# Turning the gated values of a mixture-of-experts layer by VectorE and through memory

### What is the reference?

```python
# 8 experts, 2 for each row, D = 256, F = 512
scores = einsum('bsd,ed->bse', x, Wg)
topk_scores, topk_idx = top_k(scores, 2)
probs = softmax(topk_scores)
h1 = einsum('bsd,efd->bsef', x, W1)
h2 = einsum('bsd,efd->bsef', x, W2)
hidden = silu(h1) * h2
expert_out = einsum('bsef,edf->bsed', hidden, W3)
out = sum over the two experts of probs * expert_out
```

### What does the change do?

TensorE's transposes and ScalarE's copy of them go, except for the last tile. VectorE transposes the 32x32 blocks of `hid` into `hidB`. SyncE stores `hidB` to a buffer in memory (256 KB, one transfer), waits for it to land, and loads it back into `raw` in four transfers, which move the 32-row groups across partitions. ScalarE copies `raw` into `hidT` in another order of columns; W3's rows are permuted to match. W3 of a tile now follows two tiles behind W1 and W2, not one. The tile loads move from SyncE's queue to ScalarE's, three tiles ahead, between the silu and the copy. Row numbers (`ids`, `pair_id`) have four places instead of two.

```diff
+            def hidden_out(j):                       # SyncE
+                sp.wait_ge(hidB_ready, j.n + 1)
+                sp.dma_start(hid_rows[j.place], hidB[:, j.slot, :]).then_inc(hid_stored, 16)
+            def hidden_in(j):
+                sp.wait_ge(hid_stored, 16 * j.n + 16)
                 for q in range(4):
+                    sp.dma_start(raw[32 * q:32 * q + 32, j.place, :].rearrange("q (i x) -> q i x", i=4),
+                                 hid_rows[j.place, :, P * q:P * (q + 1)].rearrange("(i q) x -> q i x", i=4)
+                                 ).then_inc(raw_loaded[j.place], 16)
...
+                for n in range(4, 8):
+                    hidden_in(t[n - 1])
+                    hidden_out(t[n])
...
+            def load_tile(j):                        # ScalarE, was SyncE
+                row = act.value_load(row_i[0:1, ds(j.n, 1)], min_val=0, max_val=E * REGION - P)
+                for q in range(4):
+                    act.dma_start(xs[32 * q:32 * q + 32, j.slot, :, :],
+                                 expert_in[ds(row, P), C // 4 * q:C // 4 * (q + 1)].rearrange("(i r) k -> r i k", i=4)
+                                 ).then_inc(xs_loaded[j.slot], 16)
+                act.dma_start(ids[:, j.place, :], expert_in[ds(row, P), C:C + 2]).then_inc(xs_loaded[j.slot], 16)
+            def side_by_side(j):
+                act.wait_ge(raw_loaded[j.place], 64 * j.quarter + 64)
+                nc.scalar.copy(hidT[:, j.slot, :].rearrange("p (c i r) -> p i c r", i=4, c=FJ),
+                               raw[:, j.place, :].rearrange("p (i c r) -> p i c r", i=4, c=FJ)).then_inc(hidT_ready, 1)
...
-            def turn(j, last):
+            def turn(j, last, done, coming):
                 silu(j)
+                if coming is not None:
+                    act.wait_ge(xsT_ready, j.n + 2)
+                    load_tile(coming)
                 if last is not None:
-                    transposed_hidden(last)
-                    result(last)
+                    side_by_side(last)
+                if done is not None:
+                    result(done)
...
+                    turn(t[n], t[n - 1], t[n - 2], t[n + 3])
...
+            def hidden_turned(j):                    # VectorE
+                dve.wait_ge(hid_ready, j.n + 1)
+                ge(dve, hid_stored, 16 * j.n - 16)
+                V.transpose(hidB[:, j.slot, :], hid[:, j.slot, :]).then_inc(hidB_ready, 1)
+            def step(j, coming):
...
+                    rows_turned(coming)
+                    gated(j, False)
+                    hidden_turned(j)
+                    pairs_of(j)
...
-            def ffn(j, e, prev, e_prev):             # TensorE
+            def ffn(j, e, done, e_done):
                 pe.wait_ge(xsT_ready, j.n + 1)
                 up(j, e, w1, 0, up_ready, sil_ready)
-                    turn_hidden(prev)
                 up(j, e, w2, 2, gt_ready, hid_ready)
-                if prev is not None:
-                    down(prev, e_prev)
+                if done is not None:
+                    down(done, e_done)
...
+                    ffn(t[n], known[n], t[n - 2], known[n - 2])
...
+            turn_hidden(tile(NT - 1))
+            down(tile(NT - 2), known[NT - 2])
+            down(tile(NT - 1), known[NT - 1])
...
-        ("W3", g["L0_ffn_W3"].transpose(0, 2, 1)),
+        ("W3", by_groups(g["L0_ffn_W3"].transpose(0, 2, 1))),
```

More of the change, by code:

```diff
@@ L88, in __init__ @@
         self.n, self.half, self.slot = n, half, slot
+class Tile:
+    def __init__(self, n, half, slot, quarter, place):
+        self.n, self.half, self.slot, self.quarter, self.place = n, half, slot, quarter, place
 def pair(i):
@@ L98, in around, with tiles_of, tile @@
     return [Batch(2 * i + k, i + k // 2, k % 2) for k in range(2, 6)]
-def six(i):
-    return [Batch(4 * i + k, 2 * i + k // 2, k % 2) for k in range(3, 9)]
+def tiles_of(i):
+    return {k: Tile(4 * i + k, 2 * i + k // 2, k % 2, i + k // 4, k % 4) for k in range(1, 12)}
+def tile(n):
+    return Tile(n, n // 2, n % 2, n // 4, n % 4)
 def fixed(n):
@@ L122, in vit_block @@
         h_kept = nc.dram_tensor("h_kept", [P, 2 * B, C], F32).ap()
+        hid_rows = nc.dram_tensor("hid_rows", [4, P, FF], F32).ap()
         k_rows = nc.dram_tensor("k_rows", [G, HG, CH, TP], F32).ap()
@@ L243, in vit_block @@
         sil = cut(26628, [FF])
+        ys = cut(28164, [2, C])
+        ids = cut(28676, [4, 2])
+        hidB = cut(28684, [2, FF])
+        raw = cut(29708, [4, FF])
         hidT = cut(27140, [2, FF])
-        ys = cut(28164, [2, C])
-        ids = cut(28676, [2, 2])
         got = cut(0, [NTILE, TOPK, C])
@@ L284, in vit_block @@
         other = sb("other", [P, 2])
-        pair_id = sb("pair_id", [P, 2], U32)
+        pair_id = sb("pair_id", [P, 4], U32)
         etab_f = sb("etab_f", [P, NT])
@@ L405, in vit_block @@
         xs_loaded = [sem(f"xs_loaded{s}") for s in range(2)]
-        ids_loaded = [sem(f"ids_loaded{s}") for s in range(2)]
+        hidB_ready = sem("hidB_ready")
+        hid_stored = sem("hid_stored")
+        raw_loaded = [sem(f"raw_loaded{s}") for s in range(4)]
         xsT_ready = sem("xsT_ready")
@@ L633, in _ @@
             sp.wait_ge(scattered, 16 * TOPK * NTILE)
-            def load_tile(j):
-                row = sp.value_load(row_i[0:1, ds(j.n, 1)], min_val=0, max_val=E * REGION - P)
-                for q in range(4):
[L638 to L649, removed]
+            def hidden_out(j):
[3 more added lines that the diff above has]
+                sp.wait_ge(hid_stored, 16 * j.n + 16)
+                for q in range(4):
+                    sp.dma_start(raw[32 * q:32 * q + 32, j.place, :].rearrange("q (i x) -> q i x", i=4),
+                                 hid_rows[j.place, :, P * q:P * (q + 1)].rearrange("(i q) x -> q i x", i=4)
+                                 ).then_inc(raw_loaded[j.place], 16)
+            hidden_out(tile(0))
+            for n in range(1, 4):
+                hidden_in(tile(n - 1))
+                hidden_out(tile(n))
+            with sp.Fori(0, (NT - 8) // 4) as i:
+                t = tiles_of(i)
+                for n in range(4, 8):
+                    hidden_in(t[n - 1])
+                    hidden_out(t[n])
+            for n in range(NT - 4, NT - 1):
+                hidden_in(tile(n - 1))
+                hidden_out(tile(n))
+            hidden_in(tile(NT - 2))
             for s in range(2):
@@ L768, in results_out @@
                 nc.gpsimd.indirect_dma_start(
-                    out=pair_out, out_offset=bass.IndirectOffsetOnAxis(ap=pair_id[:, j.slot:j.slot + 1], axis=0),
+                    out=pair_out, out_offset=bass.IndirectOffsetOnAxis(ap=pair_id[:, j.place:j.place + 1], axis=0),
                     in_=ys[:, j.slot, :], in_offset=None).then_inc(ys_stored[j.slot], 16)
[L772 to L776, removed]
+            for n in range(4):
+                results_out(tile(n))
+            with pool.Fori(0, (NT - 4) // 4) as i:
+                t = tiles_of(i)
+                for n in range(4, 8):
+                    results_out(t[n])
             for b in range(1, B, 2):
@@ L1055, in silu @@
                 nc.scalar.activation(sil, ps[:, j.slot, :], ACT.Silu).then_inc(sil_ready, 1)
+            def side_by_side(j):
+                act.wait_ge(raw_loaded[j.place], 64 * j.quarter + 64)
+                nc.scalar.copy(hidT[:, j.slot, :].rearrange("p (c i r) -> p i c r", i=4, c=FJ),
+                               raw[:, j.place, :].rearrange("p (i c r) -> p i c r", i=4, c=FJ)).then_inc(hidT_ready, 1)
             def transposed_hidden(j):
-                act.wait_ge(ht_ready, j.n + 1)
-                ge(act, y2_ready, j.n - 1)
+                act.wait_ge(ht_ready, 1)
                 nc.scalar.copy(hidT[:, j.slot, :], ps[:, 5, :]).then_inc(hidT_ready, 1)
@@ L1065, in result @@
                 nc.scalar.copy(ys[:, j.slot, :], ps[:, 6, 0:C]).then_inc(ys_ready, 1)
-            def turn(j, last):
+            def turn(j, last, done, coming):
                 silu(j)
+                if coming is not None:
+                    act.wait_ge(xsT_ready, j.n + 2)
+                    load_tile(coming)
                 if last is not None:
-                    transposed_hidden(last)
-                    result(last)
-            turn(fixed(0), None)
-            for n in range(1, 4):
-                turn(fixed(n), fixed(n - 1))
+                    side_by_side(last)
+                if done is not None:
+                    result(done)
+            act.wait_ge(etab_ready, 1)
+            act.wait_ge(zeroed, 16 * E)
+            act.wait_ge(scattered, 16 * TOPK * NTILE)
+            for n in range(3):
+                ge(act, xsT_ready, n - 1)
+                load_tile(tile(n))
+            turn(tile(0), None, None, tile(3))
+            turn(tile(1), tile(0), None, tile(4))
+            for n in range(2, 4):
+                turn(tile(n), tile(n - 1), tile(n - 2), tile(n + 3))
```

(86 more changed lines are left out.)

### What did one profiled run look like?

One profiled execution on the slowest core, in us unless ns is written; L12 is line 12 of the kernel. 1 busy time (PEld: TensorE's weight loads), 2 busy tenths in 40 slices (PEclk: granted clock), 3 DMA queues, 4 the chain that ended last, 5 costly groups with the idle time before them and its releaser, 6 DMA issues.

```text
span 773.4 us, 17154 instructions
## 1 busy us (share of the span) xinstructions
PE 560.4 (72%) x6204; PEld 400.3 (52%) x6205; DVE 444.6 (57%) x1103; ACT 305.1 (39%) x671; POOL 149.0 (19%) x181
## 2 busy tenths in 40 slices
PE   2787788876895500667687688339999999999940
PEld 2665566654774400445566566316666666666620
DVE  1589999996846999871468856812222222222216
ACT  1125688886661500864555332112222222222213
POOL 2322221221030000000530006721111111111112
PEclk9899999988885755865599699659999999999975
DMA  4211002211169874014130487321121221212126
GB/s 131 55 43 42 28 31 70 74 43 37 51 141 203 259 167 110 16 15 97 23 112 6 179 319 239 137 74 38 49 48 48 46 50 44 51 43 53 42 95 252
DMA packets 79871, 68.76 MB, mean 89 GB/s; under 512 B 36112, under 2 KB 69944, under 8 KB 79424
## 3 DMA queue, kind: packets, MB, share of 16 engines
q1 hardware_dynamic: 75200, 57.33, 27.4%
q0 software_dynamic: 3520, 9.49, 3.5%
q10 hardware_dynamic: 1088, 1.05, 0.5%
HBM read 39.60 MB, written 23.66 MB: 82 GB/s over the span
## 4 chain that ended last, share of the span: by engine, by line
PE 51%; DVE 20%; ACT 8%; issue 6%; DMA 5%; POOL 4%; SPq 2%; ACTq 2%; DVEq 0%; POOLq 0%
PE ps L1988 18%; PE ps L2003 9%; PE ps L1677 5%; DVE arena L1186 4%; DVE arena L1268 3%; POOL expert_in L760 3%; PE ps L1878 3%; ACT arena L478 2%; PE ps L1996 2%; ACTq L916 2%; PE ps L1655 2%; PE ps L1646 2%; PE ps L1756 1%; PE ps L1864 1%; PE ps L1911 1%
## 5 line engine op out<-in xcount | busy, mean ns | idle before, releaser
L1988 PE MATMUL ps<-arena 128*128 x320 | 152.3, 600 | 21.7 <-DVE arena L1587 21.7
L1587 DVE STREAM_TRANSPOSE arena<-arena 128x256 f32<-128x256 f32 x40 | 17.8, 446 | 142.2 <-DMA arena<-expert_in 142.2
L1988 PEld LDWEIGHTS ps<-arena 128*128 128x128 f32 x320 | 58.5, 193 | 64.2 <-issue 62.2
L768 POOL DMA_INDIRECT pair_out<-arena,pair_id x40 | 38.4, 960 | 197.8 <-ACT arena L1065 194.9
L2003 PE MATMUL ps<-arena 128*128 x320 | 75.7, 380 | 0.8 <-ACT arena L1060 0.8
L2003 PEld LDWEIGHTS ps<-arena 128*128 128x128 f32 x320 | 60.8, 190 | 25.7 <-issue 19.6
L1186 DVE SCALAR_TENSOR_TENSOR arena<-arena,taps 128x257 f32<-128x257 f32 x144 | 64.1, 516 | 7.8 <-ACT arena L815 7.7
L1677 PE MATMUL ps<-arena 128*128 128x257 f32 x192 | 54.5, 430 | 11.7 <-ACT arena L804 5.5
L1065 ACT COPY arena<-ps 128x256 f32<-128x256 f32 x40 | 14.9, 372 | 112.9 <-PE ps L2003 112.9
L1815 PE MATMUL ps<-arena 64*32 64x128 f32 (+1 forms) x1088 | 20.3, 277 | 53.5 <-DMA arena<-arena 47.5
L1677 PEld LDWEIGHTS ps<-arena 128*128 128x128 f32 x192 | 38.7, 211 | 24.8 <-ACT arena L815 9.9
(11 more groups left out here) (217 smaller groups left out, 1083.0 us busy)
## 6 DMA issues: line engine op xcount, KB each, us to landing
arena<-in_W SPq DMA_DIRECT2D x24, 512.0 KB, 8.8
arena<-expert_in SPq DMA_DIRECT2D x160, 32.0 KB, 1.7
arena<-pair_out SPq DMA_DIRECT2D x8, 512.0 KB, 7.0
gram<-arena SPq DMA_DIRECT2D x16, 144.0 KB, 3.8
arena<-gram SPq DMA_DIRECT2D x4, 576.0 KB, 10.3
arena<-arena SPq DMA_DIRECT2D x16, 144.0 KB
v_rows<-h SPq DMA_DIRECT2D x16, 136.0 KB, 10.4
h<-v_rows SPq DMA_DIRECT2D x4, 544.0 KB, 5.4
```

The source lines that it names most:

```text
L768: nc.gpsimd.indirect_dma_start(out=pair_out, out_offset=bass.IndirectOffsetOnAxis(ap=pair_id[:, j.slot:j.slot + 1], axis=0), in_=ys[:, j.s ...
L1988: last = mm(ps[:, bank + j.slot, :], xsT[:, j.slot, c * P:(c + 1) * P], w[:, ds(e, 1), c, :].rearrange("p o f -> p (o f)"), start=(c == 0) ...
```

### How fast was the old version?

| what | value |
|---|---|
| timed runs, median (lowest to highest) | 769.47 us (769.25 to 769.54) |
| time of the profiled execution | 775.21 us |
| its span in the profile | 773.4 us |
| mean granted TensorE clock | 0.847 |
| first and last TensorE matmul of the experts | 516.22 to 743.52 us of the span |
| TensorE busy from 540 to 740 us | the whole of each stretch, clock 1.00 |

### What was predicted before the run?

The prediction took TensorE to bound the experts' stage. From 769.5 us it took 12 us (39 tiles x 0.3 us, small waits included) and added 3 us for the start: about 761 us, range 754 to 777 us.

### Did it help?

The edit saved 1.3% of the run time.

| what | before | after |
|---|---|---|
| timed runs, median | 770.35 us (20 runs, 765.72 to 774.72) | 760.47 us (20 runs, 755.17 to 769.62) |
| ratio to before | | 0.9871 (95% interval 0.9845 to 0.9896) |
| profiled execution, its span | 775.21, 773.4 us | 759.78, 757.9 us |
| first matmul of the experts to the first load of the summed results | 516.22 to 748.63: 232.4 us | 510.98 to 731.92: 220.9 us |

The kernel is 1.3% faster, 9.9 us of 770. The two spans differ by more, 15.5 us. Of that, 5.2 us lie ahead of the experts' first matmul, where only the queue of the first tile loads was changed (from the first load to that matmul 4.1 us before and 4.3 us after).

A forecast was written before the change was run, and what follows sets the result against it.

The forecast's parts named there:

- The main cause: Experts' stage, TensorE: removing four transposes of 0.44 us takes a tile from 5.60 to 5.16 us, 17 us over 39 tiles.
- the waits of each tile: Experts' stage: added work on other engines comes close to 5.16 us, so small waits make about 5.3 us a tile.
- The store of 256 KB: SyncE's store of the turned values to memory: estimated to land in 2.5 to 3.3 us.
- SyncE's serial loop: SyncE's queue in each tile: store, landing and four issues of 1.9 us together, estimated at 4.5 to 5.3 us.
- ScalarE's work: ScalarE in each tile: load issues, silu, reordering copy and result copy, estimated near 4.8 us.
- the load of the row number: ScalarE's queue in each tile: counted within some 3.2 us of load issues, by estimate.
- the whole way of a tile: From silu through memory back to ScalarE's copy: estimated at 10 us, must fit into two tiles, 10.3 us.
- the price of the round trip: Start of the experts' stage: some 3 us lost to three loads before ScalarE's first silu and the first W3's wait.
- The way to the other side: Experts' stage: store lands in 3.5 us or more, 5.8 us a tile, about 780 us; chance of slower 0.29.

### Why was the prediction right, and which of its terms were off?

The change took TensorE's transposes of the gated values away and sent the values through memory instead. Forecast were 761 us and a range of 754 to 777; measured were 760.5 us, against 770.4 us before. The main cause of the 9.9 us is the one that was forecast: TensorE is never idle in the middle of the stage of the experts, four transposes held it for 0.44 us a tile, and without them a tile takes 5.16 us instead of 5.60, on 39 of 40 tiles. Two runs show it from both sides. With TensorE's transposes put back into the kernel after as work that nobody reads, the kernel took 1.0062 of the time before (0.9871 without them), at 5.60 us a tile. With the transposes alone left out of the kernel before (its values then come out unturned), the stage of the experts became 16.9 us shorter, at 5.16 us a tile.

**Mis-sized: the waits of each tile.** The prediction held that all the added work on the other engines comes close to 5.16 us and that small waits would make it 5.3 us a tile, 5.5 us in all. TensorE had none: between the first W3 and the last tile it waits nowhere, and a tile takes 5.16 us. Three estimates were too high.
- The store of 256 KB was put at 2.5 to 3.3 us, scaled up from a 128 KB scatter that lands in 2.4 us and a 32 KB load that lands in 1.7 us. It landed in 2.0 us, sooner than the scatter of half its size, so the scatter that GpSimd issues was no row to scale it from.
- SyncE's serial loop of store, landing and four issues was put at 4.5 to 5.3 us (the terms given add up to 4.4 to 5.2 us). It took 3.8 us in the tile read here (2.05 us from the store to the load back, 1.73 us of issues) and waited 1.2 us a tile for VectorE.
- ScalarE's work was put at 4.8 us a tile. In the tile read here it waited 0.29 us before the silu and 1.16 us for the values, so its work is about 3.7 us. The prediction had the load of the row number in it with about 0.9 us, for which it gave no row; in the trace the first tile load is issued 0.16 us after the silu ends, so no more than that of it shows.

The estimate of 10 us for the whole way of a tile from its silu through memory to ScalarE's copy was about right: 9.5 to 9.8 us in the two tiles from 652.66 and 657.90 on.

The Trainium skill, in its page DMA: Bandwidth & Descriptors, section Anatomy of one DMA — SWDGE (gpsimd) path, has for a transfer issued by GpSimd about 2.0 us that do not depend on its size, and bytes over 436 GB/s on top. As an estimate by that page, GpSimd's scatter of 128 KB would take 2.3 us, and it landed in 2.4 us before the change. Carried over to SyncE's store of 256 KB the same sum would make 2.6 us; that store landed in 2.0 us, and the measured number decides.

**Mis-sized: the price of the round trip, and its place.** The prediction put 3 us on the start, for three tile loads ahead of ScalarE's first silu and the wait of the first W3. At the start only 1.6 us of TensorE's time went: the first W3 waited that long for the first round trip. The first silu, with which that round trip begins, was indeed 1.9 us late, counted from the first matmul; 1.28 us of that is the load of ScalarE's function table, which now stands behind the tile loads and which the prediction did not have. This is read from the trace; no run moved that load. The end, which the sum did not have at all, cost more. From the last W2 to the load of the results it took 15.8 us, where it was 10.2 us. The results of the last three tiles now leave in a row of three scatters 3.93 us apart, where there were two, and the first of them left 1.7 us later, since ScalarE waited in order for the last load from memory before it copied that result. With that copy alone put first, the end shrank from 15.8 to 14.1 us. Of the 5.6 us, 1.73 us is one more W3 that now stands behind the last W2, work moved and not added, and 3.9 us are lost. Together 1.6 + 3.9 = 5.5 us, what the stage of the kernel after is longer (220.94 us) than that of the kernel before without its transposes (215.47 us). That they agree to the tenth is chance, as that run lost some 0.7 us of its own in two longer tiles, and the time of the first matmuls differs by some tenths from run to run.

So the forecast sum was -17 for the transposes, +5 for waits and +3 for the start; the stage shows -17, 0 and +5.5. Two wrong sizes nearly cancelled: the cause was forecast rightly, but that the total came within 1 us was luck. The rest of the difference between 11.5 us of stage and 9.9 us of whole time is within the interval of the ratio (8 to 12 us).

**The way to the other side.** The strongest reason for a slower kernel was that the store lands in 3.5 us or more, so that SyncE's loop or ScalarE's wait sets 5.8 us a tile and about 780 us. The mechanism is real, but its condition did not hold: the store landed in 2.0 us. With the store made three times, 4.06 us from the first store to the load back, a tile took 5.91 us and the kernel 1.0269 of the time before, about 791 us on the scale of 770.4. So 5.8 us a tile belongs to a landing of about 4 us; 3.5 us with 1.8 us of issues would, as an estimate from these rows, make 5.3 us.

### What carries over to other kernels?

Here one engine was busy without a gap, and what was taken off it was gained in full between the first and the last tile. That held because each queue on the detour of the values goes round in less than that engine's time for a tile, and because the whole detour fits into the tiles that lie between. Read the first margin from the queue's own waits (here 1.2 us a tile, and a run that added 2.0 us lost 0.75), and the second from the moment when the values are ready to the moment when they are used (here 1.4 us in the tile read). Then price the first and the last item apart: a deeper pipeline pays at its ends, and there an engine that works in order should pass on what is ready before it waits for what is not.

### What did the runs show of the hardware that had not been expected?

- In the stage of the experts size hardly told in the landing of a transfer that SyncE or ScalarE issued: 2.0 us for a store of 256 KB and 2.2 us for loads of 64 and of 32 KB, with three times the traffic of the stage before or more (153 GB/s from 540 to 700 us, where the stretches of the stage before read 41 to 51). These transfers differ in direction and in the length of their pieces too. It is no rule for the whole kernel: on the same page SyncE's stores of 144 KB took 3.9 us elsewhere, and its eight loads of 512 KB right behind this stage, issued one after the other, 8.6 us.
- The loads of 32 KB landed in 1.7 us before and in 2.2 us after, when they went out on ScalarE's queue beside the store and the load back on SyncE's. The Trainium skill, page DMA: Bandwidth & Descriptors, section Issuing engines are not separate DMA queues, has it that transfers of all issuing engines run on the same 16 DMA engines and mix there; the longer landing fits that, but no run here parts the other queue from the added traffic. With the store made three times, at 219 GB/s from 540 to 690 us, these loads landed in 2.3 us.
- The first matmul of the experts came anywhere from 510.98 to 519.55 us in the six profiles, behind code that is the same in every kernel but for the queue of the first tile loads. That is more than most effects sought here, so a stage is compared from its own first instruction.
